# Scattering each expert's results to token rows, and one recurrence of 32 batches in the LSTM

**Trace summary.** One profiled execution on the slowest core, in us unless ns is written; L12 is line 12 of the kernel. 1 busy time (PEld: TensorE's weight loads), 2 busy tenths in 40 slices (PEclk: granted clock), 3 DMA queues, 4 the chain that ended last, 5 costly groups with the idle time before them and its releaser, 6 DMA issues. The chain is left out here.

```text
span 1327.3 us, 46054 instructions
## 1 busy us (share of the span) xinstructions
PE 1161.4 (88%) x20221; PEld 843.9 (64%) x20249; DVE 690.3 (52%) x2217; ACT 474.3 (36%) x1331; POOL 120.1 (9%) x209
## 2 busy tenths in 40 slices
PE   5988886999978899799999999999886889678799
PEld 3777553877755797456666766676554579244466
DVE  3777666888866542323434443434546552246533
ACT  2444352766646243342222222222333213034233
POOL 2222101111110001300000000000000000500000
PEclk8999899999999799999999999999978889897889
DMA  7000000000000143100000000000005013100011
GB/s 301 2 1 1 1 3 1 2 2 2 2 1 3 65 133 99 25 3 4 4 4 5 4 4 4 5 4 4 2 3 127 4 57 95 40 1 2 2 40 40
DMA packets 14278, 36.59 MB, mean 28 GB/s; under 512 B 1969, under 2 KB 8113, under 8 KB 13826
## 3 DMA queue, kind: packets, MB, share of 16 engines
q1 hardware_dynamic: 13058, 31.59, 7.5%
q0 software_dynamic: 1024, 2.10, 0.7%
HBM read 31.06 MB, written 2.63 MB: 25 GB/s over the span
## 5 line engine op out<-in xcount | busy, mean ns | idle before, releaser
L2152 PE MATMUL banks<-projected_ctx,probsT_spread 128*4 128x128 f32 x4096 | 133.1, 272 | 0.0
L247 PE MATMUL banks<-constants,same_place 128*128 128x512 bf16 x378 | 105.7, 429 | 30.0 <-DMA back<-slots_out_L1f_,row 9.9
L2138 PE MATMUL banks<-scored_ctxT,h_spread 128*4 128x257 f32 x2048 | 125.0, 380 | 0.7 <-DVE h_spread L2256 0.7
L1026 ACT ACTIVATE probs<-banks,minus_top 128x257 f32<-128x257 f32 x192 | 88.9, 474 | 78.8 <-DVE minus_top L1059 78.8
L2152 PEld LDWEIGHTS banks<-projected_ctx,probsT_spread 128*4 128x4 f32 x4096 | 100.7, 87 | 7.2 <-issue 5.4
L247 PEld LDWEIGHTS banks<-constants,same_place 128*128 128x128 bf16 x406 | 40.7, 107 | 85.5 <-issue 20.7
L433 POOL TENSOR_TENSOR rstd<-var_eps,constants 128x4 f32<-128x4 f32 (+3 forms) x29 | 30.4, 1048 | 712.2 <-DVE var_eps L402 712.2
L2138 PEld LDWEIGHTS banks<-scored_ctxT,h_spread 128*4 128x4 f32 x2048 | 55.3, 87 | 44.3 <-issue 6.2
L970 PE MATMUL banks<-constants,probs 128*86 128x128 f32 x576 | 78.2, 278 | 4.5 <-ACT probs L1026 4.5
L1059 DVE TENSOR_REDUCE minus_top<-banks 128x2 f32<-128x514 f32 x96 | 63.3, 688 | 30.9 <-PE banks L961 30.9
L970 PEld LDWEIGHTS banks<-constants,probs 128*86 128x86 f32 x576 | 64.6, 124 | 6.9 <-ACT probs L1026 6.6
(11 more groups left out here) (336 smaller groups left out, 2262.1 us busy)
## 6 DMA issues: line engine op xcount, KB each, us to landing
expert<-L1f_experts_dram SPq DMA_DIRECT2D x16, 514.0 KB, 3.7
ctxT<-ctxT_dram SPq DMA_DIRECT2D x1, 4112.0 KB, 14.9
expert<-L2f_experts_dram SPq DMA_DIRECT2D x8, 514.0 KB, 3.7
ctx_rows<-ctx_rows_dram SPq DMA_DIRECT2D x8, 480.0 KB
weights<-weights_dram SPq DMA_DIRECT2D x1, 3809.0 KB, 23.6
expert<-L3f_experts_dram SPq DMA_DIRECT2D x8, 257.0 KB, 2.6
slots_out_L1f_<-slots_out SPq DMA_DIRECT2D x16, 64.0 KB, 1.6
slots_out_L2f_<-slots_out SPq DMA_DIRECT2D x8, 128.0 KB, 1.8
```

What stands on the lines that cost most here:

```text
L247: env.nc.tensor.matmul(env.bank(bank), env.same_place[:, :], env.C[:, 0:BANK // 2].bitcast(BF16), start=True, stop=True)
L1026: nc.scalar.activation(probs[k % 2][:, c, 0:KEYS], PS[:, bank_of(k, c), 0:KEYS], ACT.Exp, bias=ntop[k % 2][:, c:c + 1], accum_out=total[k ...
L2138: last = nc.tensor.matmul(PS[32 * j:32 * j + HALF, SCORES[x], 0:KEYS], hbd[x][:, j, i, :], keysT[:, 8 * j + HALF * x + i, :], start=i == 0 ...
L2152: last = nc.tensor.matmul(PS[32 * j:32 * j + HALF, CTX[x], 0:D], pT[x][:, c, j, i, :], rows[:, 8 * j + HALF * x + i, c, :], start=n == 0, ...
```

**Old kernel.**

| what | before |
| --- | --- |
| median of 3 runs | 1326.55 us (1324.86 to 1329.03) |
| profiled execution, its time and its span | 1329.09 us, span 1327.3 us |
| TensorE matmul busy | 1161.4 us (88%) |
| VectorE busy | 690.3 us (52%) |
| ScalarE busy | 474.3 us (36%) |
| GpSimd busy | 120.1 us (9%) |
| the LSTM's 32 steps, 577 to 935 us: PE busy, granted clock | 343.54 of 358.00 us, 1.00 |
| level 1 mixture after its experts, 520 to 550 us: PE, POOL busy, granted clock | 20.03, 16.93 of 30.00 us, 0.89 |
| level 2 mixture after its experts, 1132 to 1162 us: the same | 20.09, 17.28 of 30.00 us, 0.89 |

**Computes.**

```python
def attend(h):                                   # level 2, once in each of 32 steps
    q = h @ Wq.T
    alpha = softmax(einsum('bc,bsc->bs', q, context))
    ctx = einsum('bs,bsc->bc', alpha, context)
    return tanh(concatenate([ctx, h], -1) @ Wout.T + b_out)
def step(carry, x_t):
    h, c, attn = carry
    gates = concatenate([x_t, attn], -1) @ W_ih.T + b_ih + h @ W_hh.T + b_hh
    i, f, g, o = split(gates, 4, axis=-1)
    c = sigmoid(f) * c + sigmoid(i) * tanh(g)
    h = sigmoid(o) * tanh(c)
    attn = attend(h)
    return (h, c, attn), attn
...
xin  = einsum('tec,td->ecd', dispatch, xt)       # levels 1 and 2: tokens to slots of their experts
eout = einsum('ecf,efd->ecd', act(einsum('ecd,edf->ecf', xin, fc1_w) + b1), fc2_w) + b2
moe  = einsum('tec,ecd->td', combine, eout * 0.8)
```

**Modification.** In the LSTM the two interleaved recurrences become one of 32 batches. Gates, cell and hidden state are tiles of 32 columns; the attention still scores and weighs in two halves x, but both belong to the same step, and one sum of the context closes the step. A product of the identity with 512 columns is put on TensorE ahead of the scores, into a bank that is overwritten later.

In the mixtures the rows of each expert's slots are no longer stored in slot order and gathered at the end. At the start of the experts 16 indirect DMAs write each token's row number to the slot that it holds, in a list in DRAM; half way through the experts the list is read back; then each expert's slots are scattered to their tokens' rows by indirect DMAs (one for each 128 slots) as they become ready. After the last, four plain DMAs read the rows in token order. The row numbers are worked out ahead of the second expert's slots. Lists and rows in DRAM are preset at the start of the kernel (two writes of 1 MB and two small ones).

```diff
 # experts
+                    if e == n_experts // 2 - 1:
+                        sp.wait_ge(listed, 2 * TILES * LOADED)
+                        sp.dma_start(row_of_slot[:, :], token_rows[0:2 * TOKENS, :].rearrange("(p c) o -> p (c o)", p=P)
+                                     ).then_inc(S["list_read"], 16)
+                sp.wait_ge(scattered, n_tiles * LOADED)
+                rows = by_token[0:2 * TOKENS, :].rearrange("(p n t) d -> p n t d", n=2, t=TILES)
+                for i in range(4):
+                    sp.dma_start(back[:, :, 2 * i:2 * i + 2, :], rows[:, :, 2 * i:2 * i + 2, :]).then_inc(fetched[i], 16)
...
                 know_slots(0)
+                know_rows()
                 know_slots(1)
...
             def _(pool):
                 pool.wait_ge(S["rows_known"], 1)
-                for x in range(2):
-                    pool.wait_ge(kept_out[x], n_experts // 2 * LOADED)
-                for t in range(TILES):
-                    for n in range(2):
-                        at = n * TILES + t
-                        nc.gpsimd.indirect_dma_start(back[:, n, t, :], None, y_dram[:, :],
-                                                     bass.IndirectOffsetOnAxis(ap=row[:, at:at + 1], axis=0)
-                                                     ).then_inc(gathered[t], 16)
+                for n in range(2 * TILES):
+                    nc.gpsimd.indirect_dma_start(token_rows[:, :], bass.IndirectOffsetOnAxis(ap=row[:, n:n + 1], axis=0),
+                                                 env.own_rows[:, n:n + 1], None).then_inc(listed, 16)
+                pool.wait_ge(S["list_read"], LOADED)
+                for e in range(n_experts):
+                    pool.wait_ge(S["y_ready"], e + 1)
+                    for i in range(slot_tiles):
+                        at = i * n_experts + e
+                        nc.gpsimd.indirect_dma_start(by_token[:, :],
+                                                     bass.IndirectOffsetOnAxis(ap=row_of_slot[:, at:at + 1], axis=0),
+                                                     y[:, e * slot_tiles + i, :], None).then_inc(scattered, 16)
...
 # LSTM, TensorE; GATES = (0, 7), CTX, OUT = 5, 6, TURNED, SCORES = (1, 2), (3, 4)
+                gates_of_x(0, GATES[0])
+                for i in range(4):
+                    gates_of(w_h, h2, i, GATES[0])
+                for t, (now, then) in enumerate((GATES, GATES[::-1]) * (SEQ // 2)):
+                    pe.wait_ge(S["attn_ready"], FIRST + t)
+                    for i in range(4):
+                        last = gates_of(w_a, attn, i, now, last=i == 3)
+                    last.then_inc(S["gates_done"], 1)
+                    gates_of_x(t + 1, then)
+                    nc.tensor.matmul(PS[:, TURNED[0], :], ident, zT[:, 0:BANK],
+                                     start=True, stop=True)
+                    pe.wait_ge(S["h_spread"], t * 2 + 1)
                     for i in range(HALF):
                         last = score(0, i)
                     last.then_inc(S["scored"], 1)
+                    pe.wait_ge(S["h_spread"], t * 2 + 2)
                     for i in range(HALF - 1):
                         score(1, i)
+                    pe.wait_ge(S["exped"], t * 2 + 1)
+                    turn_probs(0).then_inc(S["turned"], 1)
                     score(1, HALF - 1).then_inc(S["scored"], 1)
+                    pe.wait_ge(S["pT_ready"], t * 4 + 1)
+                    for i in range(HALF):
+                        weigh(0, 0, i)
+                    pe.wait_ge(S["pT_ready"], t * 4 + 2)
+                    for i in range(HALF // 2):
+                        weigh(0, 1, i)
+                    pe.wait_ge(S["exped"], t * 2 + 2)
+                    turn_probs(1).then_inc(S["turned"], 1)
+                    for i in range(HALF // 2, HALF):
+                        weigh(0, 1, i)
+                    for c in range(2):
+                        pe.wait_ge(S["pT_ready"], t * 4 + 2 + c + 1)
+                        for i in range(HALF):
+                            last = weigh(1, c, i)
                     last.then_inc(S["summed"], 1)
+                    pe.wait_ge(S["h_ready"], t + 1)
+                    by_columns(OUT, slice(0, BATCH), w_o[:, :], h2[:, :], True, False)
+                    gates_of(w_h, h2, 0, then)
+                    pe.wait_ge(S["cx_ready"], t + 1)
+                    by_columns(OUT, slice(0, BATCH), cx[:, :], share[:, :, :].rearrange("p j i -> p (j i)"),
+                               False, True).then_inc(S["out_done"], 1)
+                    for i in range(1, 4):
+                        gates_of(w_h, h2, i, then)
...
 # LSTM, VectorE: the spread of the hidden state, once 32 batches wide
+                    nc.vector.scalar_tensor_tensor(gate_spread[:, :, :, :], by_row(gt[:, 2, :]).unsqueeze(3)
+                                                   .broadcast_to([P, 4, 8, 8]), 1.0,
+                                                   over(own_row, 1, [P, 4, 8, 8]), ALU.add, ALU.mult)
...
 # start of the kernel
+                sp.wait_ge(rows_made, 3)
+                for n in ("L1f_", "L2f_"):
+                    sp.dma_start(lists[n][0:2 * TOKENS, :].rearrange("(p c) o -> p (c o)", p=P), env.spare_rows[:, :]
+                                 ).then_inc(scratch_cleared, 16)
+                    sp.dma_start(by_token[n][0:2 * TOKENS, :].rearrange("(p c) d -> p (c d)", p=P), zeros[:, :]
+                                 ).then_inc(scratch_cleared, 16)
```

More of the change, by code:

```diff
@@ L71, in constants @@
     c["slot_number"] = np.broadcast_to(np.arange(2 * P) + 1.0, (P, 2 * P))
[L72 to L73 removed]
+    c["own_rows"] = 16.0 * p[:, None] + np.arange(16)[None, :]
+    c["spare_rows"] = c["own_rows"] + 2 * TOKENS
+    for n in (8, 16):
+        c[f"first_row{n}"] = np.tile((np.arange(n) - n)[None, None, :] - c["spare_rows"][:, :, None], (1, 1, 1)).reshape(P, 16 * n)
     c["minus_half"] = np.full((P, TILES), -0.5)
@@ L1794, in _, with scattered_experts @@
                     norm.last_pieces(dve, len(norm.pieces) - 1)
-def gathered_experts(env, X, Y, onto, z, scale, shift, gates, gatesT, places, kept, capacity, y_dram, dram, b2,
-                     n_experts, hidden, func, times=1, ahead=2):
+def scattered_experts(env, X, Y, onto, z, scale, shift, gates, gatesT, places, kept, capacity, scratch, dram, b2,
+                     n_experts, hidden, func, ahead=2):
     nc = env.nc
@@ L1810, in gathered_experts @@
     slot_tiles = C // P
-    gathered, all_back = env.gathered, times * 2 * LOADED
+    token_rows, by_token, listed, scattered = scratch
+    n_tiles = n_experts * slot_tiles
     XIN, SLOTS_OUT, HIDDEN, B2, SPARE = 0, (1, 4), (2, 3), (5, 6), 7
@@ L1820, in gathered_experts @@
         h = env.sb(s, "hidden", [P, n_f, C])
-        y = [env.sb(s, f"slots_out{i}", [P, slot_tiles, D]) for i in range(2)]
-        back = env.sb(s, "back", [P, 2, TILES, D])
+        y = env.sb(s, "slots_out", [P, n_tiles, D])
+        back = (slot_of[0] if capacity > P else env.sb(s, "back", [P, TILES, 2 * D]))[:, :, :].rearrange(
+            "p t c -> p (t c)").rearrange("p (n t d) -> p n t d", n=2, d=D)
+        row_of_slot = env.sb(s, "row_of_slot", [P, n_tiles], mybir.dt.uint32)
         work = env.sb(s, "row_work", full)
@@ L1827, in gathered_experts @@
         names = ("b2_done", "slots_known", "rows_known", "xin_done", "xin_ready", "fc1_done", "hidden_ready", "fc2_done",
-                 "y_ready")
+                 "y_ready", "list_read")
         S = {n: env.sem(s, n) for n in names}
         loaded = [env.sem(s, f"expert_loaded{i}") for i in range(ahead)]
-        kept_out = [env.sem(s, f"y_stored{i}") for i in range(2)]
+        fetched = [env.sem(s, f"fetched{i}") for i in range(4)]
         norm = onto(s)
@@ L1885, in _ @@
                 stay_busy(env, 18, SPARE)
-                for t in range(TILES):
-                    pe.wait_ge(gathered[t], all_back)
+                for i in range(3):
+                    pe.wait_ge(fetched[i], LOADED)
                     stay_busy(env, 5, SPARE)
@@ L1915, in know_rows @@
                     hot = chosen[:, :, :, :].rearrange("p n t e -> p (n t) e")
-                    nc.vector.tensor_tensor(work[:, :, :], numbers[:, :, :], over(env.c(f"first_row{C}"), 1, full), ALU.add)
+                    nc.vector.scalar_tensor_tensor(work[:, :, :], numbers[:, :, :], float(n_experts), env.c(
+                        f"first_row{n_experts}").rearrange("p (n e) -> p n e", e=n_experts), ALU.mult, ALU.add)
                     dve.drain()
@@ L1996, in context_lstm @@
         rows = products.rows
-        lastrow = [env.sb(s, f"projected_ctx_last{x}", [P, D]) for x in range(2)]
-        gx = env.sb(s, "gates_of_x", [P, SEQ, 2, 4, OWN])
+        lastrow = env.sb(s, "projected_ctx_last", [P, D])
+        gx = env.sb(s, "gates_of_x", [P, SEQ + 1, 4, BATCH])
         w_a = env.sb(s, "w_attn", [P, 4 * P])
@@ L2003, in context_lstm @@
         outs = env.sb(s, "outs", [P, BATCH, SEQ])
```

(143 more changed lines are left out.)

166 lines of the change are left out of this document (40 added, 126 removed).

**Effect.** The kernel now needs 1.5% less time.

The changed kernel takes 1307.70 us (median of 4 runs, 1305.19 to 1311.77) against 1327.79 us before: a ratio of 0.9854, 95% interval 0.9817 to 0.9890, so it is 20 us faster. The profiled execution took 1311.77 us, its span is 1310.0 us, 17.3 us less than before. The 1307.70 us lie 2.3 us outside the stated range, on the side that was given the smaller chance.

What follows compares the result with a forecast made beforehand. The prediction took TensorE to bound an LSTM step before and one recurrence's exposed chain after: +18 us there, -18 us from the mixtures (savings of 11 and 10, less 3 for preparation), so 1328 us, range 1310 to 1347.

Steps and rivals of the forecast that it cites:

- the side that was given the smaller chance: Whole kernel: faster by over 0.3%, chance 0.37, against 0.43 for slower and 0.20 for within 0.3%.
- The forecast of no change: Whole kernel: +18 us in the LSTM and -18 us from mixtures and preparation sum to about zero.
- The mixtures would save 11 and 10 us: Ends of both mixtures: 25.7 us after the last expert's results become about 14, saving 11 in level 1, 10 in level 2.
- Row numbers and presets would cost 3 us: Row numbers ahead of the second expert's slots and presets at the kernel's start: perhaps 3 us added.
- An LSTM step would take 11.7 us, 0.55 more than before, 18 us in all: LSTM: the exposed chain of one recurrence makes each of 32 steps 11.7 us, +18 us together.
- gates to scores: LSTM step: attention gates to a spread hidden state, 2.10 us before, estimated 2.2 with wider tiles.
- scores to the end of the last weighted sum: LSTM step: at most 7.7 us, 0.8 less for overlap; 8.2 taken with two turns and short softmax waits.
- from there to the context sum: LSTM step: last weighted sum to the context sum, estimated 0.25 us.
- from there to the next gates: LSTM step: context sum to the next gates, estimated 1.06 us.
- the other side of the difference: LSTM step of the kernel before, taken as 11.17 us and subtracted from the 11.7 us forecast.
- The strongest way to slower: LSTM: softmax waits of both halves don't fit behind the sums; a step takes 12.2 us, the kernel 1341 us.

**Why the prediction was wrong.**

The main cause of the outcome is the end of the two mixtures. With all indirect DMAs but the last one or two moved under the experts, the stretch from the last results to the last combination fell from 25.7 to 13.2 and 14.7 us, 23.4 us together. The kernel before with the scatter alone put in its mixtures took 1309.5 and 1312.7 us in two measurements, against 1327.8 and 1326.2 us without it: it is the whole gain within their spread. The forecast of no change came from putting 18 us of the LSTM and 3 us of preparation against it; the LSTM's price was far too high. With the scatters held until the last expert the kernel took 1347.2 us, which shows that the overlap is what pays.

- *The mixtures would save 11 and 10 us.* Right, and a little small: 12.4 and 11.0 us. The order of things was as said: a scatter, a landing, a read, then sixteen combinations without a wait between the tiles.
- *Row numbers and presets would cost 3 us.* Not seen. The first expert of level 1 was done at 469.13 us before and at 468.97 after, and the experts of the two levels took 52.9 and 47.2 us where they had taken 53.0 and 47.0. That the first mark agrees is partly luck: it lay anywhere from 463.0 to 470.6 us in the traces of kernels with the presets, and at 465.7 and 469.1 in those without, so a cost of 3 us at the start isn't ruled out.
- *An LSTM step would take 11.7 us, 0.55 more than before, 18 us in all.* This is the step that failed. The mechanism was right (a step set by TensorE's work became one set by a chain), but an undisturbed step took 11.49 us, 0.32 more than before, the recurrence grew by 7.0 us in the trace, and the kernel before with the one recurrence alone took 6 us more (1332.2 against 1326.2 us). The parts of the chain: gates to scores 2.16 us, 2.2 estimated; scores to the end of the last weighted sum 8.18, 8.2 estimated; from there to the context sum 0.07, 0.25 estimated; from there to the next gates 1.08, 1.06 estimated. So 0.2 us a step, 7 us in all, came mostly from the way from the last sum to the context sum (ends of matmuls are modelled in the profile). That 8.2 came out is partly luck: it allowed for short waits for the softmax, and no such wait is among TensorE's; instead less of the work overlapped than estimated.
- The rest came from the other side of the difference. 11.17 us was one undisturbed step; the 31 steps of the trace before had a mean of 11.26 us. Over their undisturbed step the two half recurrences of the kernel before lost 3.4 us in all, the one recurrence 1.7 us. The likely reason, which no run tests: TensorE, idle for only 0.39 us of a step in the two halves, passes on the small stalls of its instructions, and the chain of the one recurrence hides part of them.
- Next to the scatter the two halves lost 7 to 8 us to such stalls, and the difference between the two recurrences shrank to 0.8 us (1310.3 against 1309.5 us side by side). Why the stalls grew isn't settled. The traces show some products of the gates taking 0.74 us instead of 0.45, with no releaser, and the same number of instruction loads (89 packets) in that stage of both kernels. The long steps stand at the same places in both traces of the kernel with the scatter and the two halves (the 4th, 20th and 26th took 11.74, 12.11 and 11.73 us in one, 12.01, 12.21 and 11.98 in the other) and not in the kernel before (11.18, 11.15 and 11.20), so they belong to the program and aren't chance; no experiment was made on them.
- *The strongest way to slower, 12.2 us a step by waits for the softmax.* It did not come. A much worse one was not foreseen: the product ahead of the scores, which the prediction did not price, keeps the granted clock at 1.00 through the cell's chain. Without it the clock fell to about half at the scores in 19 of 31 steps, and the kernel took 1340.9 us.
- Also not foreseen: the shorter end of the mixture leaves TensorE with less to do, and the first keys of the LSTM ran at a granted clock of 0.50; the setting up took 33.2 us instead of 29.9.

With the measured 23.4 us from the mixtures, 7.0 us for the LSTM's recurrence and 3.3 for its setting up, and nothing for the presets, the same sum gives about 1327 - 23.4 + 10.3 = 1314 us. Of the remaining 6 us to 1307.7, some 4 lie in stages that the change doesn't touch, where the trace of the kernel before was the longest of all without a known cause, and the rest is within the spread of the runs.

**What to carry to other kernels.**

Work in a queue behind the last producer costs its full length; the same operations issued as each producer finishes cost only the last one, so count the operations that stand behind the last result. When a stage set by one engine is compared with one set by a chain, take the mean of all steps, not one undisturbed step: here the busy engine lost 3.4 us and more to small stalls, the chain 1.7. A product that nothing reads may hold the clock; price it by what the clock gives (33 us here), not by its own time.

**What was not expected of the hardware.**

With the product left out, TensorE was idle for 1.28 us ahead of the scores of nearly every step, in a step that is otherwise nearly full. In 19 of 31 steps the granted clock then fell to about half (0.52 in one such stretch, 4.91 instead of 3.24 us for the same records); in the other 12, after the same idle time, it stayed at 1.00. With the product the idle time there was 0.42 us and the clock stayed at 1.00.

GpSimd's indirect DMAs are held up by VectorE. In the timeline of the changed kernel's level 2 (POOL and DVE rows):

```profile
1077.57 0.96 POOL L1974 DMA_INDIRECT token_rows_L2f_<-own_rows,row  x1 [0.30 <-issue]
...
1078.73 2.28 DVE L1919 TENSOR_TENSOR slot_of<-places,constants 128x2048 f32<-128x2048 f32 x1
1078.83 3.02 POOL L1974 DMA_INDIRECT token_rows_L2f_<-own_rows,row  x1 [0.30 <-issue]
...
1082.15 0.96 POOL L1974 DMA_INDIRECT token_rows_L2f_<-own_rows,row  x1 [0.30 <-issue]
```

One that starts just after the start of the comparison of slot numbers, which reads two tiles of SBUF, ends 0.83 us after it (by the unrounded marks) and takes 3.02 us instead of 0.96. All 14 of this kernel's indirect DMAs that took 1.39 us or more started while such a comparison ran and ended 0.83 us after it; one that started 0.26 us ahead of a comparison took 0.96 us. The Trainium skill names a cause that fits in "GPSIMD Engine Reference" (Key points): GpSimd shares its SBUF interfaces with VectorE and contends with instructions that have two SBUF inputs. The trace agrees in the times, 3.02 us beside the comparison and 0.96 without; here it cost nothing that shows, as the last scatters of both levels stand clear of any comparison (0.95 or 0.96 us each).
